# First attention: the keys' preparation cut into pieces, spread over two batches, with maxima in banks of their own

### What does this kernel compute?

```python
q = _ln((x @ Wq + bq).reshape(b, s1, H, HD), qn_w, qn_b)
kv = jnp.concatenate([y_main @ Wk + bk, y_main @ Wv + bv], axis=-1).reshape(b, s2, H, 2 * HD)
k, v = _ln(kv[..., :HD], kn_w, kn_b), kv[..., HD:]
ctx = _attn(qT, k.transpose(0, 2, 1, 3), v.transpose(0, 2, 1, 3))
ctx_dca = _attn(qT, k_dca.transpose(0, 2, 1, 3), v_dca.transpose(0, 2, 1, 3))
ctx = ctx + DCA_WEIGHT * ctx_dca
return ctx @ Wo + bo
```

### What does the change do?

Every unit is cut into its pieces, and a table gives each piece its slot, before or after the slot's product with values. T, K0 and V0 are made two batches ahead, the other units one batch ahead. The maxima's scores get two banks of their own, and the scores keep one pair of banks in place of two, so the scores of a slot wait for the exponential of the slot before. ScalarE applies the norm's weight as it copies the keys out of PSUM; GpSimd multiplies by the inverse root; VectorE adds the norm's bias while it writes the high and the low part. The inverse roots stand behind the exponentials of slots 0 and 4, the splits in slots 2 and 6 of VectorE's list, and the context's load for the batch after the next comes ahead of the stacking transfers.

```diff
-PREP0 = ["T", "K0", "V0", "K1", "V1", "W0", "W1", "WD"] + [f"M{m}" for m in range(HPAIRS)] + ["R"]
-SLOTS0 = {0: (["SD"], ["T"]), 1: ([], ["OT"]), 2: (["K0"], []), 3: (["V0"], ["K1"]),
-          4: (["C"], ["V1"]), 5: (["Y"], ["W0"]), 6: (["W1"], ["WD"]), 7: (["M0"], ["M1"]),
-          8: (["M2"], ["M3"]), 9: (["M4"], ["M5"]), 10: (["M6"], ["M7"]), 11: (["R"], [])}
+SLOTS0 = {0: (["K1.0"], []),
+          1: (["K1.1", "W0.0"], ["OT.0"]),
+          2: (["K1.2"], ["W0.1"]),
+          3: (["V1.0", "V1.1"], ["V1.2"]),
+          4: (["W0.2", "M0.0", "M0.1"], ["C.0", "M0.2", "M1.0"]),
+          5: (["W1.0", "M1.1", "M1.2"], ["Y.0", "M2.0", "M2.1"]),
+          6: (["W1.1", "M2.2"], ["SD.0", "SD.1"]),
+          7: (["W1.2", "M3.0"], ["WD.0", "M3.1", "M3.2"]),
+          8: (["T.0", "M4.0", "T.1"], ["M4.1", "T.2", "M4.2", "M5.0"]),
+          9: (["K0.0", "M5.1", "M5.2"], ["K0.1", "M6.0", "M6.1"]),
+          10: (["K0.2", "M6.2", "M7.0"], ["M7.1", "M7.2"]),
+          11: (["R.0", "R.1"], ["V0.0", "V0.1", "V0.2"])}
+SUMS_AT, RSTD_AT, HALVES_AT, DCA_AT = 0, (0, 4), (2, 6), 7
+EARLY = ("T", "K0", "V0")
+LATE = ("K1", "V1", "W0", "W1", "WD", "R") + tuple(f"M{m}" for m in range(HPAIRS))
+PRO_EARLY = [f"{u}.{b}" for u in EARLY for b in range(3)]
+PRO_LATE = ([f"{u}.{b}" for u in ("K1", "V1", "W0", "W1") for b in range(3)] + ["WD.0"] +
+            [f"M{m}.{b}" for m in range(HPAIRS) for b in range(3)] + ["R.0", "R.1"])
...
+def prologue0():
+    cut = lambda pieces: [(piece.split(".")[0], int(piece.split(".")[1])) for piece in pieces]
+    return [(0, cut(PRO_EARLY)), (1, cut(PRO_LATE)), (1, cut(PRO_EARLY))]
...
-    S, O, SHARED = 0, 4, 5
+    S, M, O, SHARED = 0, 2, 4, 5
...
-    def scores_bank(j, rows):
-        return k.banks(S + 2 * (j % 2), 2, rows, HALF)
+    def scores_bank(rows):
+        return k.banks(S, 2, rows, HALF)
+    def maxima_bank(m, b):
+        return M + (3 * m + b) % 2
+    def maxima_before(batch, m, b):
+        return MPIECES * (batch + 1) + 3 * m + b
...
+                    wait_alone(k, sp, s_full, CHUNKS * batch + 1)
                     if part != "last":
-                        wait_alone(k, sp, full, ring.written(part, pair, (odd, "T", 2)))
                         load(batch + 2)
-                    wait_alone(k, sp, s_full, CHUNKS * batch + 1)
                     stack(batch + 1, 1 - odd)
...
+            def maximum(m, b, odd, batch):
                 nxt = 1 - odd
+                if b == 0 and m % 4 == 0:
+                    wait_alone(k, pe, stacked[m // 4], 16 * STACKS * (batch + 2))
+                    wait_alone(k, pe, q_ready, batch + 2)
+                at_least(pe, m_free, maxima_before(batch, m, b) - 1)
+                n = spans(b)[-1][1]
+                pe.matmul(k.bank(maxima_bank(m, b), (0, TT), n), k.q_diag[nxt][0:PARTS, m, :, :],
+                          k.key_stack[nxt][0:PARTS, m, b, 0:n], start=True, stop=True).then_inc(m_full, 1)
+            def piece(part, pair, odd, name, b, batch):
+                if name[0] == "M":
+                    maximum(int(name[1]), b, odd, batch)
+                    return
+                key = (odd, name, b)
+                behind = {"K0": ("T", b), "V0": ("K0", b), "V1": ("K1", b), "Y": ("C", 0)}.get(name)
+                ring.wait_bank(pe, part, pair, key, behind and (odd, *behind))
                 at = SHARED + ring.bank(part, key)
                 if name == "T":
-                    pe.wait_ge(loaded, 16 * LOADS * (batch + 2))
+                    pe.wait_ge(loaded, 16 * LOADS * (batch + 3))
...
-            def scores(part, batch, odd, j):
+            def scores(batch, odd, j):
                 if j == 0:
                     pe.wait_ge(row_ready, batch + 1)
-                if not (part == "first" and odd == 0 and j < 2):
-                    pe.wait_ge(exp_done, CHUNKS * batch + j - 1)
+                at_least(pe, exp_done, CHUNKS * batch + j)
                 b, c = chunk_cols(j)
                 for half in range(2):
-                    last = scored(scores_bank(j, (0, CH0))[:, half, :], half, odd, b, slice(c, c + CH0))
+                    last = scored(scores_bank((0, CH0))[:, half, :], half, odd, b, slice(c, c + CH0))
                 last.then_inc(s_full, 1)
...
+            def inverse_root(read):
+                wait_alone(k, a, free_a, read)
+                a.activation(k.krs[:, :, :], k.krs[:, :, :], ACT.Exp, scale=-0.5).then_inc(rstd, 1)
...
+                    for lo, hi, dca in spans(b):
+                        c = 4 if dca else 2
+                        a.activation(k.kc[:, h, b, lo:hi], k.bank(at, (0, P), hi - lo, lo), ACT.Identity,
+                                     scale=k.lnwb[:, c:c + 1], bias=k.bias_w[:, c + h:c + h + 1])
+                        last = a.activation(k.ksq[:, b, lo:hi], k.bank(at, (0, P), hi - lo, lo), ACT.Square,
+                                            bias=k.bias_c[:, c + h:c + h + 1])
...
+                        if j in RSTD_AT and not (part == "last" and odd):
+                            inverse_root(first_half_logs(part, pair, odd) if j == RSTD_AT[0] else
+                                         ring.was_read(part, pair, (odd, "V1", 2)))
...
-            def normalise_keys(nb, h):
-                v.wait_ge(rstd, 2 * nb + h + 1)
-                v.tensor_tensor(k.kc[:, h, :, :], k.kc[:, h, :, :], k.krs[:, :, :], ALU.mult
-                                ).then_inc(khat, 1)
+            def split_keys(nb, h):
                 v.wait_ge(khat, 2 * nb + h + 1)
-                v.tensor_scalar(k.kc[:, h, :, 0:SPAN0], k.kc[:, h, :, 0:SPAN0],
-                                k.lnwb[:, 2:3], k.lnwb[:, 3:4], ALU.mult, ALU.add)
-                v.tensor_scalar(k.kc[:, h, 2, SPAN0:BANK], k.kc[:, h, 2, SPAN0:BANK],
-                                k.lnwb[:, 4:5], k.lnwb[:, 5:6], ALU.mult, ALU.add).then_inc(keys_fin, 1)
-                v.wait_ge(keys_fin, 2 * nb + h + 1)
-                v.tensor_copy(k.key_hi[:, h, :, :], k.kc[:, h, :, :]).then_inc(hi_done, 1)
+                parts = (((slice(None), h, slice(None), slice(0, SPAN0)), 3),
+                         ((slice(None), h, 2, slice(SPAN0, BANK)), 5))
+                for part, c in parts:
+                    last = v.tensor_scalar(k.key_hi[part], k.kc[part], k.lnwb[:, c:c + 1], None, ALU.add)
+                last.then_inc(hi_done, 1)
                 v.wait_ge(hi_done, 2 * nb + h + 1)
-                v.tensor_tensor(k.key_lo[:, h, :, :], k.kc[:, h, :, :], k.key_hi[:, h, :, :], ALU.subtract
-                                ).then_inc(lo_done, 1)
-            def unit(part, pair, odd, name, batch):
-                for b in range(pieces0(name)[0]):
-                    piece(part, pair, odd, name, b, batch)
-                if name == f"M{HPAIRS - 1}":
-                    v.wait_ge(free_v, ring.was_read(part, pair, (odd, name, 2)))
+                for part, c in parts:
+                    last = v.scalar_tensor_tensor(out=k.key_lo[part], in0=k.kc[part], scalar=k.lnwb[:, c:c + 1],
+                                                  in1=k.key_hi[part], op0=ALU.add, op1=ALU.subtract)
+                last.then_inc(lo_done, 1)
...
+                        if j in HALVES_AT and not (part == "last" and odd):
+                            split_keys(batch + 1, HALVES_AT.index(j))
...
+            def normalise(nb, h):
+                g.wait_ge(rstd, 2 * nb + h + 1)
+                g.tensor_tensor(k.kc[:, h, :, :], k.kc[:, h, :, :], k.krs[:, :, :], ALU.mult).then_inc(khat, 1)
...
+                    g.wait_ge(s_full, CHUNKS * batch + 1)
+                    diagonal(batch + 1, 1 - odd)
+                    for h in range(2):
+                        normalise(batch + 1, h)
+                    clear_duplicates(1 - odd, ring.was_read(part, pair, (odd, "WD", 0)))
```

More of the change, by code:

```diff
@@ L84 @@
 class Ring:
+    ORDER = ("pro", "first", "mid", "last", "epi")
+    AHEAD = {"first": "pro", "mid": "mid", "last": "mid", "epi": "last"}
     def __init__(self, full, free, **lists):
@@ L93, in __init__ @@
         self.start, at = {}, {"n": 0, **{r: 0 for r in free}}
-        for part in ("pro", "first", "mid", "last", "epi"):
+        for part in self.ORDER:
+            assert part == "epi" or len(lists[part]) % 3 == 0
             self.start[part] = dict(at)
@@ L98, in __init__ @@
                 at[r] += times * self.per_turn(part, r)
+        assert [r for _key, r in lists["first"][-3:]] == [r for _key, r in lists["mid"][-3:]]
     def per_turn(self, part, reader):
@@ L104, in place, with offset, at_turn @@
         return [k for k, _r in self.lists[part]].index(key)
[L106 to L111, removed]
+    def offset(self, part, place, reader):
+        return self.start[part][reader] + sum(reader in ("n", r) for _key, r in self.lists[part][:place])
+    def at_turn(self, part, pair, n, reader):
+        return (pair - 1) * self.per_turn(part, reader) + n if part == "mid" else n
@@ L113, in bank, with reader @@
```

(209 more changed lines are left out.)

70 lines of the change are left out of this document (13 added, 57 removed).

### Where does the old version spend its time?

The page is one execution under the profiler, slowest core; times in us unless marked ns, Lnnn a source line. Parts: engine busy times, 40 slices in busy tenths (PEclk is TensorE's granted clock), DMA queues, the critical chain, the costliest instruction groups (busy, mean ns, idle before and its releaser), DMA issues. The chain is left out here.

```text
span 3846.1 us, 88682 instructions
## 1 busy us (share of the span) xinstructions
PE 3107.6 (81%) x34164; PEld 2203.5 (57%) x34164; DVE 2369.6 (62%) x3391; ACT 2060.8 (54%) x2759; POOL 986.7 (26%) x608
## 2 busy tenths in 40 slices
PE   3688887888888888888634789999999999999756
PEld 1355555555555555555523467777777777777556
DVE  6356654555556555655689567777777777777501
ACT  2455665566555665566313356666666666666411
POOL 5000000000000000000214045555555455555311
PEclk9788998899889988889756899999999999999878
DMA  1222221222222222222200221111111111110124
GB/s 47 66 65 59 67 66 44 60 66 60 51 62 63 67 53 57 59 64 51 90 0 7 107 114 56 49 41 41 54 49 41 41 41 53 50 42 34 64 87 140
DMA packets 138038, 224.04 MB, mean 58 GB/s; under 512 B 22391, under 2 KB 98968, under 8 KB 136505
## 3 DMA queue, kind: packets, MB, share of 16 engines
q1 hardware_dynamic: 135257, 215.00, 19.4%
q0 software_dynamic: 2528, 5.12, 0.4%
HBM read 119.59 MB, written 22.21 MB: 37 GB/s over the span
## 5 line engine op out<-in xcount | busy, mean ns | idle before, releaser
L2144 POOL TENSOR_TENSOR probs_lo<-probs,probs_hi 125x896 f16<-125x896 f32 x384 | 733.8, 1911 | 747.2 <-ACT probs_hi L1978 747.2
L930 ACT ACTIVATE probs<-psum 124x896 f32<-124x896 f32 x384 | 355.1, 925 | 595.3 <-PE psum L750 594.8
L1972 ACT ACTIVATE probs<-shifted,mask_bias 125x896 f32<-125x896 f32 x384 | 400.1, 1042 | 491.1 <-DVE shifted L2019 486.2
L1001 DVE TENSOR_REDUCE maxima<-psum 112x1 f32<-112x496 f32 (+1 forms) x1024 | 475.3, 537 | 60.9 <-PE psum L791 60.5
L1879 PE MATMUL psum<-rows_hi,probs_hi 125*128 125x129 f16 x2688 | 478.5, 221 | 18.1 <-POOL probs_lo L2144 11.3
L1883 PE MATMUL psum<-rows_hi,probs_lo 125*128 125x129 f16 x2688 | 477.2, 221 | 0.0
L1881 PE MATMUL psum<-rows_lo,probs_hi 125*128 125x128 f16 x2688 | 476.4, 220 | 0.0
L2066 DVE CUSTOM_DVE_ANT_0 masked<-psum,bias_row 128x1500 bf16<-128x1500 f32 x224 | 385.4, 1720 | 146.8 <-PE psum L1836 136.0
L2019 DVE TENSOR_TENSOR shifted<-psum,shift 125x896 f32<-125x896 f32 x384 | 417.4, 1087 | 60.8 <-PE psum L1864 60.4
L1978 ACT ACTIVATE probs_hi<-shifted,mask_bias 125x896 f16<-125x896 f32 x384 | 394.3, 1027 | 0.0
L791 PE MATMUL psum<-key_stack,q_diag 96*112 96x496 f16 (+1 forms) x768 | 299.1, 444 | 89.1 <-DVE maxima L1001 66.0
(11 more groups left out here) (367 smaller groups left out, 5435.6 us busy)
## 6 DMA issues: line engine op xcount, KB each, us to landing
key_stack<-key_hi SPq DMA_DIRECT2D x512, 96.0 KB
key_stack<-key_lo SPq DMA_DIRECT2D x256, 96.0 KB
rows<-in_ctx_dram SPq DMA_DIRECT2D x32, 750.0 KB
bias_row<-bias_scratch SPq DMA_DIRECT2D x32, 750.0 KB, 3.9
rows_raw<-in_ctx_dram SPq DMA_DIRECT2D x96, 248.0 KB
w<-in_L_ffn_w_dram SPq DMA_DIRECT2D x16, 1024.0 KB, 7.7
q_hi_scratch<-q_stage_hi SPq DMA_DIRECT2D x4, 1792.0 KB, 5.7
q_lo_scratch<-q_stage_lo SPq DMA_DIRECT2D x4, 1792.0 KB, 9.4
```

The lines of the kernel that those rows point to most:

```text
L1001: last = v.tensor_reduce(k.maxima[:, m, c:c + 1], k.bank(at, (0, TT), hi - lo, lo), AX.X, ALU.max)
L1972: a.activation(k.probs[j % 2][0:CH1, :, :].rearrange("p h c -> p (h c)"), src, ACT.Exp, bias=bias, scale=SCALE1 / (UP * UP)).then_inc(p_do ...
L2144: g.tensor_tensor(k.probs_lo[j % 3][:, :], k.probs[j % 2][0:CH1, :, :].rearrange("p h c -> p (h c)"), k.probs_hi[j % 3][:, :], ALU.subtrac ...
```

### What were the times without the change?

| what | number |
|---|---|
| profiled execution | 3847.88 us, span 3846.1 us |
| first and last start of a copy of a keys' piece (line 902; first and last batch) | 122.6 and 1814.5 us |
| TensorE busy from 700 to 900, 900 to 1100, 1100 to 1300 us | 164.70, 164.00, 164.92 us |
| its granted clock in these | 0.91, 0.90, 0.91 |
| VectorE, ScalarE, GpSimd busy from 900 to 1100 us | 110.72, 111.05, 8.87 us |
| exponential of a slot (line 930) | 925 ns |
| inverse root (line 920) | 1484 ns |
| product with it, on VectorE (line 955) | 1757 ns |
| norm's weights, two shapes (lines 958, 960) | 1310 and 279 ns |
| high parts, low parts (lines 964, 966) | 960 and 1758 ns |
| one maximum over 496 columns (line 1001) | 662 ns |

### Did it help?

Slower: a run takes 4.5% more time than it did.

The kernel after took 4013.64 us (median of 4 runs, 4005.5 to 4014.85) beside 3836.52 us before (median of 4 runs): 177 us slower, a ratio of 1.0446 with an interval from 1.041 to 1.0482. Its profiled execution has a span of 4011.1 us, 165.0 us more than that of the kernel before.

The account below looks back on a forecast made before the run. TensorE's batch in the first attention bounds: 42 us work, 1.5 maxima pacing, 9.5 stack waits and 2 loop turn make 55 us, 0.7 more a batch. Some 22 us plus about 10 us prologue give 3870 us, likely 3720 to 3950.

Parts of the forecast that it names:

- stack waits: First attention: TensorE reaches each half's first maxima before the key stack lands, some 5 and another 4 us; 9.5 us summed.
- pacing by the maxima: First attention: TensorE held to the pace of the maxima, 1.5 us a batch.
- the turn of the loop: First attention: about 2 us a batch of TensorE idle time remains where the loop over batches turns.
- The links: Half 0's key chain: scores, exponential, inverse root, GpSimd product, split near 6.8 us, high parts, transfers, landing near 19 us.
- the times named up to the split: Half 0's chain: 0.5 us scores, 0.9 exponential, 1.5 inverse root, 3.2 product; split can begin near 6.8 us.
- 1.68 us for 896 columns: Measured basis for the key product on GpSimd, estimated at 3.2 us.
- the price of TensorE's work, 42 us a batch: First attention: TensorE's own work, without waits, put at 42 us of each 55 us batch.
- The longer start: Before the loop over batches: the longer prologue adds about 10 us.
- The gain that the forecast named: First attention: TensorE's waits for squared keys, maxima and shift, together 5.6 us a batch, nearly all go.
- The strongest way to the other side: Stack lands in time for both halves, the 5.6 us are kept, kernel ends near 3675 us; 0.34 faster by over 1%.

### Why was the prediction wrong in its size?

**The mechanism was right as far as it went, and the direction was a weak call.** I forecast 3870 us with an upper bound of 3950 us, and the kernel took 4013.64 us. The forecast lay within 1% of the kernel before, and I gave only a chance of 0.42 to a kernel slower by over 1%. The forecast mechanism was that the first maxima of each half stand in the table before their stack of keys can have landed, so that TensorE, which takes its work in order, waits some 5 us in half 0 and 4 us in half 1. In the batch read, from 1007.6 to 1061 us of the trace, these waits are 5.08 and 6.25 us. Over the whole run there are 328.5 us in 63 times; without the one that lies ahead of the loop that is 10.5 us a batch against the 9.5 forecast (5 and 4, and half a microsecond that the forecast does not assign). TensorE's idle time in all was forecast at 13 us a batch (9.5 of stack waits, 1.5 of pacing by the maxima, 2 at the turn of the loop); measured it is 12.9 (178 of 800 us idle, of a batch of 58.2 us). The nearness of this sum is partly luck: the pacing was only 0.3 us a batch, and the stack waits were longer.

Luck is in the 5 us of half 0 too. Counted from the batch's first scores, TensorE was to arrive at 13.7 us and the stack at 19; in the batch read TensorE arrived at 16.2 and started at 21.3 us, both over 2 us later. The links do not add up as written either: the times named up to the split sum to 6.1 us and not 6.8, and 1.68 us for 896 columns gives 2.9 us for the product's 1536, not 3.2. The product took 3.43 us, the split began at 9.0 us, and the transfers took 8.8 us to issue in place of 7.4 (the forecast took the shortest case: in the kernel before, the 8 of a half's high part took 4.95 to 6.10 us to issue). In half 1 the split was to begin near 26 us and began at 30.8, behind maxima that had themselves waited for the stack of half 0. So TensorE, there at 36.7, waited until 43.0 us.

**The main cause is these waits, with the slow clock behind them.** With the maxima reading the stack of the batch at work, which has long landed, and with the wait for the next stack moved to the first scores that use it, the kernel took 3515.81 us: 498 us under the changed kernel, with the same number and shape of instructions (the shift is then taken from other keys). With the same chain and the maxima placed later, two slots for half 0 and one for half 1, it took 3711.72 us. With the split of half 1 alone one slot earlier it took 3788.77 us, and the wait at half 1 was gone in all but 5 of 31 batches while that at half 0 stayed. All three are under the kernel before, 3837.98 us, the last by 1.4%.

**The step that failed is the price of TensorE's work, 42 us a batch.** The forecast added 42 us of work to the 13 us of idle time. Its price of 0.9 us a piece comes from a row in a stretch with a granted clock of 1.00 (1041.3 to 1044.4 us of the trace before), though the kernel before spent 43.7 us a batch on the work (658 of 800 us, of a batch of 53.1), at a clock of 0.90. The forecast itself names 44 to 45 us, and gives no reason for the fall to 42. And it put at nothing what the waits do to the clock. Measured after, the work takes 45.2 us, at a granted clock of 0.85 to 0.86. In the batch read the clock was 0.99 to 1.00 in the stretches of work around the two waits, and 0.50 for 4.6 and 3.4 us behind them. Without the stack waits the same instructions took 39.9 us a batch at 0.97 to 0.99, so it is the added waits that lower the clock. So the waits cost 10.2 us of idle time a batch, and another 5.3 us in slow matmuls. The 42 us were short by 3.2 us a batch, about 100 us in 31 batches. The Trainium skill describes this under "HAM oscillation — how this bites in real kernels" on the page "TensorE: Matmul & The Clock Gate": a kernel that waits on a transfer in every tile starts each tile at the lower clock. The trace agrees, with a granted clock of 0.50 behind both waits of the batch read.

**A smaller step was the batch's length before.** I took 54.3 us, which the forecast does not work out; by the exponentials of the slots it is 53.1 us. A batch of 55 us then looks 0.7 us longer, where it would have been 1.9: some 37 us in all. Together the two steps make 4.4 us a batch, 136 us, nearly all of the 144 us between forecast and result. The longer start was forecast at 10 us and took 7.6. (The two profiled executions are 165 us apart, the medians 177 us.)

**The gain that the forecast named was there.** 5.6 us a batch of waits for squares, maxima and shift were to go. The kernel that does not wait for the stack in its loop is 322 us faster than the one before, 10.4 us a batch: 6.6 of idle time and 3.8 of TensorE's work, at a clock of 0.97 to 0.99 in place of 0.90. The strongest way to the other side, a stack in time at 3675 us, did not come about by itself; moving the maxima one and two slots later comes near it, with 3711.72 us.

**What was not the cause.** One pair of scores banks in place of two, put into the kernel before alone, gave 3827.59 us beside 3837.98. The product on GpSimd takes 3.43 us where VectorE took 1.757, yet it stands in the kernel of 3515.81 us too. In the batch read it ended at 1014.63 us, and the split began only at 1016.63, behind the attention's sums, since VectorE takes its list in order. From 700 to 1500 us of the changed kernel the profile shows no time in which VectorE stood idle for the product before a split. So the product is longer than it was but is not what the splits waited for there; the kernel with it back on VectorE was not run. The context's load, which the change puts ahead of the stacking on the same queue, did not hold it up in the batch read either: its last issue ended at 1016.92 us, and the stacking began at 1018.11, right behind the high parts.

### What carries over to other kernels?

When the preparation of the next turn is spread over slots, write down for each transferred tile when its chain can end, from the first instruction to the landing, and place the first use behind it in the order of the engine that takes its work in order. Here the chain took 20 us from the exponential to the first maxima of half 0, and two more slots of other work ahead of these, and one ahead of those of half 1, were worth 302 us. The Trainium skill has this as a rule on the page "DMA: Bandwidth & Descriptors", "Rules for kernel authors": issue the transfer early, compute, and wait late; the kernel with the later maxima agrees, with 3.0 us of stack waits in place of 328.5. And a wait of TensorE is to be priced with the slow stretch behind it: here 5.3 us of slower work came with 10.2 us of idle time.

### What had not been expected of the hardware

The slow clock lies behind the wait more than in it. In the batch read the granted clock was 1.00 in the 10.6 us before the first stack wait, 0.79 on average in the 5.1 us of the wait, and 0.50, that is 1.2 GHz, in the next 4.6 us, of which TensorE was busy 4.57; then it was 0.99 again. Behind the turn of the loop, from 1007.6 to 1013.2 us, it was 0.51.
